# Two convolution layers on NCHW images: x and the result in row order through GpSimd, the intermediate through ScalarE

## The chip, the cores and the metric

One core of a Trainium2 chip runs the kernel. The metric is the device time of one execution in microseconds, as the median of several runs; beside it stands one execution that was profiled, with its own time. Three runs of the kernel before gave 4412.85, 4425.15 and 4429.07 us.

## The reference

x is float32 of shape (8 images, 8 channels, 1024 rows, 1024 columns). Two layers follow one another, each a group normalization without scale or shift (4 groups of 2 channels, over a whole image), a 3x3 convolution from 8 to 8 channels with padding 1 and bias, and the sum with the layer's input:

```python
x = x + _L0_conv_ref(_gn(x), L0_conv_weight, L0_conv_bias)
x = x + _L1_conv_ref(_gn(x), L1_conv_weight, L1_conv_bias)
return x
```

## The kernel before

**Tiles.** Two images (a pair) are worked on at once, image 0 on partitions 0 to 63 and image 1 on 64 to 127. On its 64 partitions an image has 8 input rows of 8 channels, and a matmul of 64 by 64 with a banded weight matrix makes 6 output rows of 8 channels from them; three shifts along the columns (the kw of the convolution) add up in PSUM. 8 rows in and 6 out are a band, two bands a unit (12 output rows), 85 units a window, and a last step of 4 rows with one band: 86 steps. A unit is 24 matmuls of 512 columns. Normalization is folded into weights and bias; the sum with the input is an identity in the weights.

**Windows.** A window is one layer of one pair. They run in the order layer 0 of pair 0, layer 0 of pair 1, layer 1 of pair 0, layer 0 of pair 2, layer 1 of pair 1, layer 0 of pair 3, layer 1 of pair 2, layer 1 of pair 3 (`WINDOWS`, L72). So the first, second, fourth and sixth window read x and store the intermediate (`mid` in DRAM), the others read `mid` and store the result. Before the first window the statistics of pair 0 are taken from a pass over x; those of the later pairs are loaded beside the first five windows, and those of the intermediate are taken by VectorE from the evicted tiles.

**Order in DRAM.** x and the result have channels outermost: two channels of an image lie 1024 x 1024 x 4 bytes, 4 MiB, apart. `mid` has rows outermost (row, then channel), so a unit's rows of one image lie in one run. The partitions of a tile of x are therefore in the order image, channel, row, those of a tile of `mid` in the order image, row, channel, and the bands of weights, the identities and `own_group` are made for either order.

**Queues.** SyncE issues the statistics loads (1 MiB each, 8 KB a partition, hardware queue 1). ScalarE issues the loads of the convolution (hardware queue 10): in `load`, a unit of x is two transfers, one a band, each of both images (128 partitions, 4 KB each, L446); a unit of `mid` is two transfers, one an image, each of both bands (64 partitions, 2 x 4 KB each, L465). GpSimd issues all stores (software queue 0): in `store`, a unit of `mid` is two transfers, one an image (96 partitions, L349), a unit of the result two transfers, one a band, each of both images (96 partitions, L361). In layer 0 the last step's x is loaded by one transfer an image with channels outermost (L453). Every transfer also posts small completion packets to a semaphore.

**Order of the work.** Each engine runs `in_order` over the 86 steps of each window. Tiles of the input are in a ring of 4 slots: when unit u has been convolved, its slot is loaded with unit u + 4. ScalarE's step waits for `conv_done`, evicts (in layer 0 both images, L428; in layer 1 one half, L436, while VectorE evicts the other, L657), and issues the load of unit u + 4; its sequencer issues that while the eviction runs. The load waits for the convolution alone, through the same queue. GpSimd's step waits for the eviction and issues the stores; at the end of a window it also writes the padding columns of the next window's first four slots (`write_pads`, L369). Eviction waits until the store of the unit four earlier has landed (`stored`), and VectorE's statistics of the intermediate (L633) have read it. TensorE waits for the input (`x_loaded`), and for the PSUM bank of two units earlier (`wait_for_bank`). Before the first load of a layer-1 window ScalarE waits until that pair's stores have landed (`wait_for_mid`).

At setup ScalarE loads the constants in 34 transfers (32 of them of weights, each with 8 rows outermost, L398 and L401) and the first 4 units of x; GpSimd makes the identities and `own_group`.

Of the kernel before, what the change touches and what calls it, by code (L numbers as in the profile page):

```python
# [10 lines left out]
P = 128  # L11
HALF = P // 2
CH = 8
# [84 lines left out]

class Unit:


    def __init__(self, win, b, k=0):
        self.win, self.b, self.k = win, b, k
        self.last = b == LAST
        self.n = k * RING + b
        self.bank = b % 2
        at = win.w * STEPS + b
        self.slot, self.turn = at % RING, k + at // RING
# [4 lines left out]
        self.out_turn = k + at // RING  # L113
# [25 lines left out]


def last_stores(w):

    return sum(2 if v.layer == 0 else LAST_ROWS for v in WINDOWS[:w])
# [19 lines left out]
def conv_preact_blocks(nc: bass.Bass, x: bass.AP, taps: bass.AP, bias_in: bass.AP,  # L163
# [5 lines left out]
    with ExitStack() as ctx:  # L169
# [18 lines left out]
        own_group = sb("own_group", [P, 2, BOTH])  # L188
# [29 lines left out]
        CONSTANTS = 9  # L218
        x_loaded = [sem(f"x_loaded{s}") for s in range(RING)]
        stored = [sem(f"stored{s}") for s in range(RING)]  # L220
        stored_last = sem("stored_last")
# [31 lines left out]
        def _(sp):  # L253
# [28 lines left out]
            for s in range(RING):  # L282
                sp.wait_ge(stored[s], 32 * len(range(s, len(WINDOWS) * UNITS, RING)))
            sp.wait_ge(stored_last, 16 * last_stores(len(WINDOWS)))


        @block.gpsimd
        def _(pool):
            pool.memset(ident0[:, :], 0.0)
            pool.memset(ident1[:, :, :], 0.0)  # L290
            pool.memset(own_group[:, :, :], 0.0)
# [3 lines left out]
            for i in range(2):  # L295
# [4 lines left out]
                    [[-1, ROWS_IN], [-ROWS_IN, CH]], ALU.is_equal, 0.0, 0, 1)  # L300
                for kind in range(3):
# [3 lines left out]
                        .rearrange("p (c t) -> p c t", t=ROWS_OUT)[:, :, 0:rows],  # L305
                        one[half, 0:CH * rows].rearrange("p (c t) -> p c t", t=rows),
                        [[-1, CH], [-CH, rows]], ALU.is_equal, 0.0, -CH * first, 1)
                last.then_inc(constants, 1)
            pool.wait_ge(constants, 3)
            pool.affine_select(own_group[:, 0], one[:, 0:BOTH], [[-2 * ROWS_IN, BOTH]], ALU.is_ge,  # L310
                               0.0, 0, 1).then_inc(constants, 1)
            pool.wait_ge(constants, 4)
            pool.affine_select(own_group[:, 0], own_group[:, 0], [[2 * ROWS_IN, BOTH]], ALU.is_ge,
                               0.0, 2 * ROWS_IN - 1, -1).then_inc(constants, 1)
            pool.wait_ge(constants, 5)
            pool.wait_ge(setup_loaded, SETUP)
            for i in range(2):
                half = slice(HALF * i, HALF * (i + 1))
                last = pool.tensor_scalar(own_group[half, 1, GROUPS * i:GROUPS * (i + 1)],
# [3 lines left out]
            pool.wait_ge(constants, 6)  # L323
# [5 lines left out]
            pool.wait_ge(constants, 7)  # L329
            pool.affine_select(mid_group[:, :, :], mid_group[:, :, :], [[0, 2], [0, GROUPS]],  # L330
                               ALU.is_ge, 0.0, -VALID, 1).then_inc(constants, 1)
            pool.wait_ge(constants, 8)
# [3 lines left out]

            def wait_for_result(unit):
                pool.wait_ge(evicted_a, unit.count + 1)
                pool.sem_inc(results_seen)
                if unit.win.layer == 1:  # L340
                    pool.wait_ge(evicted_v, unit.layer_count + 1)
                    pool.sem_inc(results_seen)

            def store(unit):
                win, slot = unit.win, unit.out_slot
                if win.layer == 0:
                    rows = LAST_ROWS * CH if unit.last else OUT_ROWS
                    for i in range(2):
                        pool.dma_start(mid[win.image + i, bass.ds(unit.n * OUT_ROWS, rows), :],  # L349
                                     out_tile[VALID:VALID + rows, slot, i]) \  # L350
                          .then_inc(stored_last if unit.last else stored[slot], 16)
                    return
                pair = out[win.image:win.image + 2].rearrange("n c r w -> (n c) r w")
                if unit.last:
                    for r in range(LAST_ROWS):
                        pool.dma_start(pair[:, LAST_ROW + r, :],  # L356
                                     out_tile[VALID + r:VALID + OUT_ROWS:ROWS_OUT, slot, 0]) \
                          .then_inc(stored_last, 16)
                    return
                for band in range(BANDS):  # L360
                    pool.dma_start(pair[:, bass.ds(unit.n * UNIT_ROWS + band * ROWS_OUT, ROWS_OUT), :],  # L361
                                 out_tile[VALID:VALID + OUT_ROWS, slot, band]) \
                      .then_inc(stored[slot], 16)

            def write_pads(unit):
                earlier = unit.before(RING)
                if earlier is not None:
                    pool.wait_ge(conv_done, earlier.count + 1)
                pool.tensor_copy(x_tile[:, unit.slot, :, 0:SIDE + 2:SIDE + 1],  # L369
                                 pad[:, unit.win.parity]).then_inc(pads_written, 1)  # L370
# [528 lines left out]
```

## Time and profile before

| What | Value |
|---|---|
| Runs | 4412.85, 4425.15, 4429.07 us (median 4425.15) |
| Profiled execution, its own time | 4422.72 us |
| Its span in the profile | 4420.7 us |
| Granted TensorE clock, mean | 0.968 |
| Chain of waits that ended last | TensorE 52%, DMA 39%, VectorE 3%, no wait seen 3% |
| DMA over the span | 1524.67 MB, 345 GB/s |

The profile is of one execution. Busy times are those of the engine's own instructions; issuing a DMA counts as busy on GpSimd only. The DMA share is the time that the packets of a queue took, as a share of 16 engines over the stretch: when the shares of all queues add up to 1, no engine of the 16 was ever free. The windows below start and end at the first matmul of each. In the table of stretches a row gives for each engine the busy time and the count of instructions, then the granted TensorE clock, the DMA share and the rate in GB/s.

### The profile page before, as it was taken

Reading aid. Unit: us, or ns where it says so; the run is one execution under the profiler, and the core shown is the slowest. Engines: PE = TensorE matmul, PEld = TensorE weight load, DVE = VectorE, ACT = ScalarE, POOL = GpSimd, SP = SyncE. Lnnn points to the kernel's source line nnn. Section 1 sums busy time; section 2 is a strip of 40 time slices with the busy share of each in tenths; the row PEclk is TensorE's granted clock in tenths of the full one; section 3 lists DMA queues with packets and bytes.
Section 4 is the critical chain, followed back from the end, with each engine's and each line's share of the span. In section 5 each row is a group of like instructions: output and inputs, shape, how many; then the busy total and the mean of one; then the engine's idle time right before and its main releaser. Section 6 shows DMA issues by size and latency. Waiting matters only on the chain.

```text
span 4420.7 us, 88413 instructions
## 1 busy us (share of the span) xinstructions
PE 3769.6 (85%) x33328; PEld 1521.6 (34%) x33328; DVE 2459.2 (56%) x3384; ACT 1499.5 (34%) x1389; POOL 713.8 (16%) x1441
## 2 busy tenths in 40 slices
PE   0187778988898888898889978799999999999998
PEld 0032223433333333343333333234443333453433
DVE  7866666555555555555555555554445444554444
ACT  0032223433333333333333333334443343433433
POOL 0011111111111111111111111111211111121111
PEclk9999999999999999999999999999999999999999
DMA  9899999999999999999999999999999999999999
GB/s 348 342 365 383 379 370 339 340 377 378 372 345 321 337 340 331 318 346 382 377 376 340 330 335 330 330 330 334 358 354 344 319 330 327 336 322 330 339 334 305
DMA packets 388575, 1524.67 MB, mean 345 GB/s; under 512 B 49376, under 2 KB 49504, under 8 KB 355680
## 3 DMA queue, kind: packets, MB, share of 16 engines
q10 hardware_dynamic: 198368, 717.45, 52.1%
q0 software_dynamic: 153216, 536.96, 31.8%
q1 hardware_dynamic: 36864, 268.45, 16.4%
q8 instruction: 94, 1.54, 0.2%
q14 instruction: 33, 0.27, 0.0%
HBM read 985.80 MB, written 536.87 MB: 344 GB/s over the span
## 4 chain that ended last, share of the span: by engine, by line
PE 52%; DMA 39%; DVE 3%; issue 3%; ACTq 2%; ACT 1%; DVEq 0%; POOL 0%; POOLq 0%; SPq 0%
PE conv L574 52%; DMA x_tile<-mid_dram 20%; DMA x_tile<-x_dram 18%; DVE bn_x L623 2%; DMA stat_tile<-x_dram 1%; ACTq L446 1%; DVE bn_mid L633 1%; ACTq L465 1%; ACT out_tile L428 0%; ACT out_tile L436 0%; DVEq L623 0%; DVE mv_x L662 0%; PE conv L549 0%; DVE bn_mid L786 0%; ACTq L413 0%
## 5 line engine op out<-in xcount | busy, mean ns | idle before, releaser
L574 PE MATMUL conv<-x_tile,wts 64*64 64x512 f32 x32832 | 3749.9, 607 | 438.3 <-issue 205.3
L574 PEld LDWEIGHTS conv<-x_tile,wts 64*64 64x64 f32 x32832 | 1499.3, 136 | 2670.0 <-issue 2607.9
L657 DVE TENSOR_SCALAR out_tile<-conv,bias 64x1024 f32<-64x1024 f32 x684 | 878.2, 1284 | 1002.2 <-PE conv L574 996.7
L633 DVE BATCH_NORM_STATS2 bn_mid<-out_tile 128x512 f32 (+1 forms) x1376 | 850.1, 681 | 913.8 <-ACT out_tile L428 879.4
L436 ACT ACTIVATE out_tile<-conv,bias 64x1024 f32<-64x1024 f32 x684 | 758.8, 1109 | 1329.0 <-PE conv L574 1324.6
L428 ACT ACTIVATE out_tile<-conv,bias 128x1024 f32<-128x1024 f32 x680 | 720.2, 1110 | 1358.0 <-PE conv L574 1358.0
L623 DVE BATCH_NORM_STATS2 bn_x<-stat_tile 128x512 f32 (+1 forms) x1024 | 630.5, 679 | 29.0 <-DMA stat_tile<-x_dram 26.2
L349 POOL DMA_DIRECT2D mid_dram<-out_tile x688 | 346.9, 506 | 1768.0 <-ACT out_tile L428 1653.3
L361 POOL DMA_DIRECT2D out_dram<-out_tile x680 | 348.5, 514 | 1722.8 <-DVE out_tile L657 1642.1
L504 PE MATMUL conv<-share,average 128*128 128x8 f32 x24 | 4.2, 271 | 201.2 <-DVE share L676 201.2
L504 PEld LDWEIGHTS conv<-share,average 128*128 128x128 f32 x24 | 3.5, 199 | 206.8 <-issue 206.8
L477 ACT ACTIVATE root<-var 128x8 f32<-128x8 f32 x8 | 1.7, 208 | 167.2 <-DVE var L720 167.0
L668 DVE BATCH_NORM_AGGREGATE mv_mid<-bn_mid 128x2 f32<-128x1020 f32 (+1 forms) x16 | 39.5, 2472 | 0.1
L369 POOL COPY x_tile<-pad 128x4 f32<-128x4 f32 x32 | 6.3, 202 | 163.5 <-DVE pad L747 163.5
L662 DVE BATCH_NORM_AGGREGATE mv_x<-bn_x 128x2 f32<-128x192 f32 x32 | 29.9, 984 | 0.3
L549 PEld LDWEIGHTS conv<-taken,band 64*64 64x64 f32 x384 | 16.5, 144 | 6.4 <-issue 4.0
L549 PE MATMUL conv<-taken,band 64*64 64x1 f32 x384 | 16.3, 201 | 2.3 <-DVE taken L745 2.3
L422 ACT ACTIVATE out_tile<-conv,bias 64x1024 f32<-64x1024 f32 x8 | 8.9, 1108 | 24.5 <-PE conv L574 24.5
L477 ACT ACT_TABLE_LOAD x1 | 1.3, 1283 | 35.2 <-issue 35.2
L356 POOL DMA_DIRECT2D out_dram<-out_tile x16 | 7.8, 495 | 10.4 <-DVE out_tile L657 10.4
L424 ACT ACTIVATE out_tile<-conv,bias 64x1024 f32<-64x1024 f32 x8 | 8.9, 1108 | 0.1
L553 PE MATMUL conv<-bias_col,ident 64*64 64x1 f32 x64 | 8.0, 193 | 0.0
(54 smaller groups left out, 66.8 us busy)
## 6 DMA issues: line engine op xcount, KB each, us to landing
x_tile<-x_dram ACTq DMA_DIRECT2D x680, 512.0 KB, 12.0
x_tile<-mid_dram ACTq DMA_DIRECT2D x680, 512.0 KB, 13.2
stat_tile<-x_dram SPq DMA_DIRECT2D x256, 1024.0 KB, 9.9
mid_dram<-out_tile POOLq DMA_DIRECT2D x680, 384.0 KB, 8.8
out_dram<-out_tile POOLq DMA_DIRECT2D x680, 384.0 KB, 9.3
x_tile<-x_dram ACTq DMA_DIRECT2D x8, 256.0 KB
x_tile<-mid_dram ACTq DMA_DIRECT2D x8, 256.0 KB
mid_dram<-out_tile POOLq DMA_DIRECT2D x8, 128.0 KB, 6.2
```

Of the source, the lines that this page charges most:

```text
L349: pool.dma_start(mid[win.image + i, bass.ds(unit.n * OUT_ROWS, rows), :], out_tile[VALID:VALID + rows, slot, i]) \
L361: pool.dma_start(pair[:, bass.ds(unit.n * UNIT_ROWS + band * ROWS_OUT, ROWS_OUT), :], out_tile[VALID:VALID + OUT_ROWS, slot, band]) \
L428: last = act.activation(out_tile[0:parts, slot, i], conv[0:parts, bank, i], ACT.Identity, bias=bias[0:parts, win.parity, edge, i:i + 1])
L436: last = act.activation(out_tile[0:HALF, slot, band], conv[half, bank, 0], ACT.Identity, bias=bias[half, win.parity, kind, 0:1])
L446: act.dma_start(x_tile[:, slot, band, 1:SIDE + 1], rows.rearrange("n c r w -> (n c) r w")) \
L465: act.dma_start(x_tile[half, slot, :, 1:SIDE + 1], both) \
L549: last = nc.tensor.matmul(to, band1[half, kind, kw, own] if layer else band0[half, kw, own], taken[half, :], start=(kw == 0), stop=(not la ...
L574: last = nc.tensor.matmul(conv[HALF * band:HALF * (band + 1), bank, i, c:c + BANK], weights(unit, i, band, kw), x_tile[HALF * i:HALF * (i ...
L623: last = dve.bn_stats(bn_x[:, bass.ds(t * STAT_PARTS + q, 1), :].rearrange("p a b -> p (a b)"), stat_tile[:, s, q * BANK:(q + 1) * BANK])
L633: last = dve.bn_stats(bn_mid[0:parts, unit.win.pair % 2, i, bass.ds(unit.n * 2 + h, 1), :] .rearrange("p a b -> p (a b)"), out_tile[0:part ...
L657: last = dve.tensor_scalar(out_tile[HALF:P, slot, band], conv[half, bank, 1], bias[half, win.parity, kind, 1:2], None, ALU.add)
L668: return dve.bn_aggr(mv_mid[:, region, i, :], bn_mid[:, of.pair % 2, i, first:end, :] .rearrange("p a b -> p (a b)"))
```

## The change

Loads and stores change queues by layer. In layer 0, x is loaded by GpSimd, right after the convolution of the unit four earlier (`wait_for_slot`, `load_x`), and ScalarE stores the intermediate after its own eviction (`store_mid`). In layer 1, ScalarE loads the intermediate as before (`load_mid`) and GpSimd stores the result (`store`). A unit of x is now four transfers, one for each band of each image: 64 partitions of 4 KB, in the order row, channel. A unit of the result is four transfers of 48 partitions in that order. The transfers of the intermediate keep their form. With row order everywhere, `own_group`, the identity of layer 0, the band of weights of layer 0 and the copy into `band1` are made in one order for both layers. Semaphores are now apart for the two layers (`mid_loaded`, `mid_stored`, `out_stored`), with counts worked out by `stores_through` and `loads_through`. GpSimd issues the first 16 transfers of x before it makes its constants.

```diff
+STORES = (2, 4)
+LOADS = (4, 2)
...
         @block.gpsimd
         def _(pool):
+            def wait_for_slot(unit):
+                pool.wait_ge(conv_done, unit.count + 1)
+                pool.sem_inc(results_seen)
+
+            def store(unit):
+                win, slot = unit.win, unit.out_slot
+                for i in range(2):
+                    own = VALID + CH * ROWS_OUT * i
+                    image = out[win.image + i]
...
+                    for band in range(BANDS):
+                        row = unit.n * UNIT_ROWS + band * ROWS_OUT
+                        pool.dma_start(image[:, bass.ds(row, ROWS_OUT), :]
+                                       .rearrange("c t w -> t c w"),
+                                       out_tile[own:own + CH * ROWS_OUT, slot, band]) \
+                            .then_inc(out_stored[slot], 16)
+
+            def load_x(unit):
+                win, slot = unit.win, unit.slot
+                for i in range(2):
+                    half = HALF * i
...
+                    for band in range(BANDS):
+                        rows = x[win.image + i, :, bass.ds(row_in(unit, band), ROWS_IN), :]
+                        pool.dma_start(x_tile[half:half + HALF, slot, band, 1:SIDE + 1],
+                                       rows.rearrange("c t w -> t c w")) \
+                            .then_inc(x_loaded[slot], 16)
+
+            for b in range(RING):
+                load_x(Unit(WINDOWS[0], b))
...
                 def step(unit, in_loop):
-                    wait_for_result(unit)
-                    store(unit)
+                    if win.layer == 1:
+                        wait_for_result(unit)
+                        store(unit)
                     following = unit.after(RING)
+                    if following is not None and following.win.layer == 0:
+                        wait_for_slot(unit)
+                        load_x(following)
...
-                if win.layer == 0 and not unit.last:
-                    for band in range(BANDS):
-                        rows = x[win.image:win.image + 2, :, bass.ds(row_in(unit, band), ROWS_IN), :]
-                        act.dma_start(x_tile[:, slot, band, 1:SIDE + 1],
-                                     rows.rearrange("n c r w -> (n c) r w")) \
-                          .then_inc(x_loaded[slot], 16)
-                    return
...
+            def store_mid(unit):
+                win, slot = unit.win, unit.out_slot
+                act.wait_ge(evicted_a, unit.count + 1)
+                rows = LAST_ROWS * CH if unit.last else OUT_ROWS
+                for i in range(2):
+                    act.dma_start(mid[win.image + i, bass.ds(unit.n * OUT_ROWS, rows), :],
+                                  out_tile[VALID:VALID + rows, slot, i]) \
+                        .then_inc(mid_stored_last if unit.last else mid_stored[slot], 16)
...
-            for b in range(RING):
-                load(Unit(WINDOWS[0], b))
             take_root(0)
...
                     evict(unit)
+                    if win.layer == 0:
+                        store_mid(unit)
                     following = unit.after(RING)
-                    if following is not None:
-                        if following.b == 0 and following.win.layer == 1:
+                    if following is not None and following.win.layer == 1:
+                        if following.b == 0:
                             wait_for_mid(following.win)
-                        load(following)
+                        load_mid(following)
...
-                pe.wait_ge(x_loaded[slot], (unit.turn + 1) * 32)
+                pe.wait_ge(loaded[win.layer][slot], 16 * unit.loads)
```

## Rows read from the trace of the kernel before

**Rows 1.** The page: busy time of the engines, and DMA share in 40 slices.

```profile
PE 3769.6 (85%) x33328; PEld 1521.6 (34%) x33328; DVE 2459.2 (56%) x3384; ACT 1499.5 (34%) x1389; POOL 713.8 (16%) x1441
...
DMA  9899999999999999999999999999999999999999
```

**Rows 2.** Stretches: the eight windows, in order.

```profile
209.20:824.30 615.10, 500.05 (x4184) 189.21 (x4186) 372.88 (x629) 184.61 (x175) 86.44 (x173) 0.94 0.99 358
824.30:1348.80 524.50, 468.65 (x4184) 193.95 (x4178) 302.74 (x510) 184.70 (x176) 87.45 (x176) 0.98 1.01 362
1348.80:1922.70 573.90, 487.12 (x4151) 188.67 (x4147) 312.62 (x336) 189.90 (x172) 88.90 (x176) 0.94 1.01 331
1922.70:2445.30 522.60, 474.17 (x4192) 187.17 (x4186) 300.48 (x507) 184.61 (x176) 88.44 (x178) 0.97 1.01 366
2445.30:3013.80 568.50, 483.80 (x4153) 186.07 (x4148) 312.65 (x336) 189.91 (x172) 88.88 (x176) 0.94 1.01 331
3013.80:3467.40 453.60, 449.14 (x4192) 188.19 (x4186) 224.40 (x380) 184.68 (x175) 88.45 (x178) 1.00 1.02 347
3467.40:3942.60 475.20, 452.57 (x4172) 195.15 (x4167) 237.20 (x213) 189.88 (x172) 88.90 (x176) 1.00 1.01 329
3942.60:4413.40 470.80, 450.34 (x4091) 189.57 (x4083) 219.57 (x172) 189.71 (x172) 89.24 (x175) 1.00 1.00 330
```

**Rows 3.** DMA queues in the first window: packets, MB, share of 16 engines.

```profile
q10 hardware_dynamic: 24288, 88.46, 42.9%
q0 software_dynamic: 18889, 66.35, 28.3%
q1 hardware_dynamic: 8928, 65.02, 28.0%
```

**Rows 4.** DMA queues in the second window.

```profile
q10 hardware_dynamic: 24554, 89.42, 50.9%
q0 software_dynamic: 19065, 66.86, 33.4%
q1 hardware_dynamic: 4608, 33.56, 17.0%
```

**Rows 5.** DMA queues in the third window.

```profile
q10 hardware_dynamic: 24513, 89.19, 52.3%
q0 software_dynamic: 19110, 67.05, 30.9%
q1 hardware_dynamic: 4608, 33.56, 17.3%
```

**Rows 6.** DMA queues in the sixth window.

```profile
q10 hardware_dynamic: 24737, 90.07, 63.4%
q0 software_dynamic: 19220, 67.29, 38.0%
```

**Rows 7.** DMA queue 10 in the seventh window.

```profile
q10 hardware_dynamic: 24532, 89.28, 63.9%
```

**Rows 8.** DMA queue 10 over the whole span.

```profile
q10 hardware_dynamic: 198368, 717.45, 52.1%
```

**Rows 9.** Stretches before the first window: x beside statistics loads, then statistics alone.

```profile
32.00:72.00 40.00, 0.00 (x0) 0.00 (x0) 19.51 (x32) 1.28 (x1) 1.11 (x6) 1.00 1.02 298
100.00:195.00 95.00, 0.00 (x0) 0.00 (x0) 94.51 (x153) 0.00 (x0) 0.00 (x0) 1.00 1.01 421
```

**Rows 10.** The page: GpSimd's store issues, and its pads with the wait before them.

```profile
L349 POOL DMA_DIRECT2D mid_dram<-out_tile x688 | 346.9, 506 | 1768.0 <-ACT out_tile L428 1653.3 <-issue 63.0 <-ACT out_tile L424 34.5
L361 POOL DMA_DIRECT2D out_dram<-out_tile x680 | 348.5, 514 | 1722.8 <-DVE out_tile L657 1642.1 <-issue 55.0
L369 POOL COPY x_tile<-pad 128x4 f32<-128x4 f32 x32 | 6.3, 202 | 163.5 <-DVE pad L747 163.5
```

**Rows 11.** ScalarE: its load issues of x by line (ns least, median, most), and its evictions.

```profile
L446 ACTq DMA_DIRECT2D x_tile<-x_dram x680: 543/552/6416, 24.2 to 3437.3; - x170
...
L428 ACT ACTIVATE out_tile<-conv,bias 128x1024 f32<-128x1024 f32 x680 | 720.2, 1110 | 1358.0 <-PE conv L574 1358.0
```

More of the change, by code:

```diff
@@ L96, in x_slot, with stores_through, loads_through, last_stores @@
     return j * win.x_each // RING
+LAST_STORES = (2, 2)
+STORES = (2, 4)
+LOADS = (4, 2)
+def stores_through(win, s, b=UNITS):
+    windows = [v for v in WINDOWS[:win.w] if v.layer == win.layer]
+    return STORES[win.layer] * (
+        sum((v.w * UNITS + c) % RING == s for v in windows for c in range(UNITS))
+        + sum((win.w * UNITS + c) % RING == s for c in range(min(b + 1, UNITS))))
+def loads_through(win, s, b):
+    windows = [v for v in WINDOWS[:win.w] if v.layer == win.layer]
+    return LOADS[win.layer] * (
+        sum((v.w * STEPS + c) % RING == s for v in windows for c in range(STEPS))
+        + sum((win.w * STEPS + c) % RING == s for c in range(b + 1)))
+def last_stores(win):
+    return LAST_STORES[win.layer] * (1 + same_layer_before(win))
 class Unit:
@@ L107, in __init__ @@
         at = win.w * STEPS + b
-        self.slot, self.turn = at % RING, k + at // RING
+        self.slot = at % RING
+        self.loads = LOADS[win.layer] * k + loads_through(win, self.slot, b)
         self.count = k * RING + at
@@ L289, in _, with write_pads @@
+            def write_pads(unit):
+                earlier = unit.before(RING)
+                if earlier is not None:
+                    pool.wait_ge(conv_done, earlier.count + 1)
+                pool.tensor_copy(x_tile[:, unit.slot, :, 0:SIDE + 2:SIDE + 1],
+                                 pad[:, unit.win.parity]).then_inc(pads_written, 1)
+            for b in range(RING):
+                load_x(Unit(WINDOWS[0], b))
             pool.memset(ident0[:, :], 0.0)
             pool.memset(ident1[:, :, :], 0.0)
-            pool.memset(own_group[:, :, :], 0.0)
+            pool.memset(own_group[:, :], 0.0)
@@ L322, in _ @@
             last.then_inc(constants, 1)
-            pool.wait_ge(constants, 6)
+            pool.wait_ge(constants, 4)
             for region, steps in ((0, UNITS), (1, 1)):
@@ L335, in _ @@
                                VALID + OUT_ROWS - 1, -1).then_inc(constants, 1)
[L337 to L351, printed above, removed]
-                    return
[L353 to L359, printed above, removed]
-                for band in range(BANDS):
[L361 to L370, printed above, removed]
             pool.wait_ge(pad_known, 1)
@@ new lines, in load_mid @@
+                    rows = mid[win.image + i, bass.ds(first * CH, HALF), :]
+                    step = row_in(unit, 1) - first if isinstance(unit.n, int) else ROWS_OUT
+                    both = bass.AP(rows.tensor, rows.offset,
+                                   [rows.ap[0], [step * CH * SIDE, BANDS], rows.ap[1]])
+                    act.dma_start(x_tile[half, slot, :, 1:SIDE + 1], both) \
+                        .then_inc(mid_loaded[slot], 16)
+            def store_mid(unit):
[6 more added lines that the diff above has]
+                        .then_inc(mid_stored_last if unit.last else mid_stored[slot], 16)
@@ L468, in wait_for_mid @@
             def wait_for_mid(win):
-                done = next(v.w for v in WINDOWS if v.layer == 0 and v.pair == win.pair) + 1
+                done = next(v for v in WINDOWS if v.layer == 0 and v.pair == win.pair)
                 for s in range(RING):
-                    act.wait_ge(stored[s], 32 * len(range(s, done * UNITS, RING)))
-                act.wait_ge(stored_last, 16 * last_stores(done))
+                    act.wait_ge(stored[0][s], 16 * stores_through(done, s))
+                act.wait_ge(stored_last[0], 16 * last_stores(done))
```

104 lines of the change are left out of this document (53 added, 51 removed).

## The prediction

> **What bounds the kernel now.** I read the page's busy shares and its slices first. TensorE is busy 85% of the span, while the 16 DMA engines are busy in nine tenths or more of every slice but one [rows 1]. Next comes the table of the eight windows [rows 2]: four convolve x (first, second, fourth, sixth), four convolve the intermediate. The DMA share is 0.99 to 1.02 in all eight, so the DMA engines are full. TensorE is as good as full only in the sixth (449.14 of 453.60 us) and waits in the first five. So a window's length is what its packets cost: the sum over its queues of packets times mean packet time, divided by 16 engines.
>
> That price comes from the DMA view of each window, as share x 16 x length / packets, the small completion packets counted in. The loads of the convolution are on queue 10:
> - x, first window: 0.429 x 16 x 615.1 us / 24288 = 173.8 ns [rows 3]; second 174.0 [rows 4]; sixth 186.0 [rows 6].
> - intermediate, third window: 0.523 x 16 x 573.9 / 24513 = 195.9 ns [rows 5]; seventh 198.0 [rows 7].
>
> The second and third windows carry the same work: the same packet counts within 0.3% on all three queues. Yet the third is 49.4 us longer, and its statistics loads (queue 1), whose code is the same, cost 344.7 ns against 309.6. Stores (queue 0) cost the same, 147.0 and 148.5 ns [rows 4, 5]. So something in the intermediate's windows makes loading dearer. Two things differ there: a load covers 64 partitions (one image) instead of 128, and the result is stored channel by channel, 4 MiB apart, instead of in one run. The change alters both sides of this, and the forecast hangs on which one pays.
>
> **The change part by part.**
>
> *x loads.* Two transfers of 128 partitions a unit become four of 64. The data packets stay 256 of 4 KB a unit. In partitions to a transfer the new load is like the intermediate's, and that is the nearest row, so I take its price. First window: (195.9 - 173.8) x 24288 / 16 = 33.5 us, and its statistics loads go with it, (344.7 - 308.7) x 8928 / 16 = 20.1 us. Second: 21.9 x 24554 / 16 = 33.6, and 35.1 x 4608 / 16 = 10.1. The fourth has the second's work: 43.7 again. Sixth, at the seventh's price: (198.0 - 186.0) x 24737 / 16 = 18.6. Sum: 53.6 + 43.7 + 43.7 + 18.6 = 160 us. Bounds: the lower end is the price of a store, 147 ns, which gives 27 x 24400 / 16 = 41 us back in three windows and 4 in the sixth, where TensorE has no more to give: -127 us. The upper end adds the same surcharge again to the windows of x: +320 us.
>
> *Result stores.* Two transfers of 96 partitions become four of 48. The row that is nearest is the store price, and it is the same for the two orders in DRAM (147.0 and 148.5 ns), so I take zero. If 48 partitions make a store dearer as 64 seem to make a load: 22 x 19110 / 16 = 26 us a window, 105 us over four. If the stores' order is what makes loads dear, it gives back 134 us (first rival).
>
> *Completion packets.* Two transfers more a unit post 32 packets more; 688 x 32 = 22016. In the sixth window stores take 0.380 x 16 x 453.6 = 2758 us for 16428 data packets and 2792 small ones [rows 6]; at the fastest rate in the trace, 421 GB/s [rows 9], a 4 KB packet takes 155.7 ns, which leaves at most 72 ns for a small one. Bounds: 0 to 22016 x 72 / 16 = 99 us. I take zero, as the sixth window's loads also stand above 155.7 with few small packets among them: the excess looks like contention.
>
> *GpSimd.* It issues four transfers a unit in place of two, at 506 to 514 ns [rows 10]: 2.06 us of a unit's 5.3 to 7.2 us (453.60 / 86 to 615.10 / 86). In the last four units ahead of the fourth and sixth window it issues four stores and then four loads, 4.1 us of 6.6. Behind its new wait on the convolution stand only that unit's loads and pads. Without this cover (a unit under 2.1 us) it would bound; none is near. Before the start it issues 16 loads, 8.2 us, within its 163.5 us of waiting for the first pads [rows 10].
>
> *ScalarE.* Its two issues a unit stay two, at 552 ns [rows 11], but the stores now wait for its own two evictions of 1110 ns: 2.2 + 1.1 = 3.3 us, in a unit of 5.3 or more. The next eviction queues behind them and still comes in time; TensorE, which waits for the bank two units later, has nearly two units. Zero; without the cover, up to 1.1 us a unit. The load of x leaves ScalarE's queue for GpSimd's, and is issued at the end of the same convolution as before; its last quarter some 1 us later. With DMA queues full for a whole window that costs nothing. Weights and identity in another row order have the same shapes: zero.
>
> **Sum:** 160 us on the profiled execution's 4422.7 us; the median of the runs is 2.4 us above that, so 4425 + 160 = **4585 us**.
>
> **The rivals.**
>
> *It gets faster: the order in DRAM pays.* Channels of x and of the result lie 4 MiB apart. If stores to 16 such places at once are what makes loads dear, then with rows outermost the third and fifth window fall to the second's and fourth's length (49.4 + 45.9 us), the seventh and eighth to the sixth's, where TensorE stands (21.6 + 17.2) [rows 2]: -134 us, **4291 us** with x as it is, and up to 127 us less if x loads gain too. For it: statistics loads alone move 421 GB/s, but 298 GB/s while the first loads of x run beside them [rows 9]. Against it: x, read with that pitch, is cheaper than the intermediate, read in one run; and a store with the pitch costs what one without it costs. The Trainium skill bears on this ("DMA: Bandwidth & Descriptors", Latency and other measured facts): copies whose rows lie 4 MiB apart fell to about half the rate, which padding restored; by it the sum would be about 4164 us, with both gains. By that rule the windows of x would be the dear ones, and the trace has them at 347 to 366 GB/s against 329 to 331 [rows 2].
>
> *Nothing moves.* 64 partitions cost no more than 128, the intermediate's price is its own, and new orders give nothing: 4425 us. Against it: the DMA engines have no slack in which a change of price could hide.
>
> *Stores pay as well:* 160 + 105 us, 4690 us.
>
> *Far slower: few engines.* The new transfers have 8 and 6 rows as their outermost dimension, the old ones 16 or 96. Queue 10 counts 198368 packets [rows 8]. Its data are 2 x (340 x 256 + 4 x 128) = 175104 plus 1024 at setup, which leaves 22240 completions for 1410 transfers: 16 each would be 22560, and the 320 missing are 8 for each of the 40 transfers whose outermost dimension is 8 (32 of weights, 8 of a window's last x rows). So on that queue such a transfer runs on 8 engines. If GpSimd's did, and always on the same ones, x loads would cost twice and result stores 16/6 as much on their engines. Sixth window: 24737 x 186.0 / 8 = 575, with 172 us of stores on every engine 747 us instead of 454. In the second it is 24554 x 174.0 / 8 = 534, with 264 us of stores and statistics 798 instead of 525; in the seventh the stores take 2837 / 6 = 473 (the third window's), with 304 us of loads 777 instead of 475. Some 290 us a window is near 2300 us, **6700 us**. It decides wherever the engines are not taken in turn. The Trainium skill ("DMA: Bandwidth & Descriptors", Why a DMA increments its semaphore by 16 and not by 1) has the rule that the engines number the largest divisor, up to 16, of both outermost sizes, with GpSimd's taken in turn; the count on queue 10 agrees with its first half, and no row shows the second.
>
> **How the numbers follow.** Forecast 0.40; order in DRAM pays 0.31; nothing moves 0.13; stores pay as well 0.11; few engines 0.05. About 0.5% is what a measurement of this kernel can tell from no change. That gives faster 0.31, same 0.13, slower 0.56. The range runs from 4270 us, which takes in the first rival without a gain on x, to 4750 us, which takes in dearer stores and part of the completion packets; left out are the rest of the first rival (0.13) and few engines (0.05). The forecast's own range is 4500 to 4690.
>
> **What would show it.** Right: queue 0's packets in the windows of x, then loads, at 190 to 200 ns; first, second, fourth and sixth window near 669, 568, 566 and 472 us; the others within 2%; stores of the result still near 148 ns; GpSimd near 1400 us busy. Wrong: the third and fifth window at 520 us (order in DRAM pays); windows of x below 500 us; DMA share well under 1 with loads landing late (few engines). If TensorE's waits move to ScalarE's evictions, the cover that I named for its stores was too thin.

## The result and the profile after

The changed kernel took 4944 us (median of 10 runs, 4914 to 4994) against 4425: a ratio of 1.118 (95% interval 1.114 to 1.121). Slower, as forecast, but by 519 us where 160 were forecast, and outside the range.

The page of the changed kernel: busy times, packets, and the two queues that changed.

```profile
PE 3898.9 (79%) x33328; PEld 1494.2 (30%) x33328; DVE 2460.0 (50%) x3384; ACT 1499.6 (30%) x1389; POOL 1519.9 (31%) x2799
...
DMA packets 608547, 1525.58 MB, mean 309 GB/s; under 512 B 269344, under 2 KB 269472, under 8 KB 575648
...
q0 software_dynamic: 395136, 628.02, 45.3%
q10 hardware_dynamic: 176416, 627.27, 40.9%
```

The same bytes move at 309 GB/s where it was 345, and there are 220 thousand more packets under 512 B. The count on GpSimd's queue 0 suggests what they are: it issues 2 x 1360 transfers and 24 of last steps, and 395136 / 2744 = 144 exactly. (e1 and e2 below, which change one half each, give 144 for the transfers of x alone and for those of the result alone.) So a transfer posts 144 packets whether it has 64, 48 or 32 data packets. 144 is 16 x 9: 8 packets and a completion on each engine. With 8 data packets an engine, 64 fill 8 engines, 48 fill 6 and 32 fill 4; each of the other engines then gets 8 small packets without data, called fillers here. So I read that the transfers of x run on 8 engines and those of the result on 6, and that 198144 fillers are posted. The trace's packet records agree in number: queue 0 has 242048 packets of 4 bytes, which is 198144 and 16 completions for each of 2744 transfers.

The eight windows of the changed kernel, columns as in [rows 2]:

```profile
218.30:898.30 680.00, 511.80 (x4162) 186.93 (x4166) 372.89 (x629) 182.56 (x173) 185.77 (x343) 0.87 1.01 322
898.30:1519.40 621.10, 498.13 (x4190) 191.63 (x4188) 302.97 (x510) 184.67 (x175) 181.66 (x337) 0.93 1.03 307
1519.40:2151.50 632.10, 492.04 (x4150) 184.31 (x4144) 312.85 (x336) 192.03 (x174) 195.84 (x354) 0.89 1.03 301
2151.50:2779.50 628.00, 504.79 (x4180) 190.55 (x4182) 300.53 (x506) 182.56 (x173) 182.94 (x340) 0.92 1.03 304
2779.50:3414.90 635.40, 501.97 (x4156) 187.26 (x4151) 312.83 (x336) 192.03 (x174) 196.28 (x356) 0.90 1.03 296
3414.90:3936.70 521.80, 467.85 (x4194) 181.76 (x4198) 224.36 (x378) 182.56 (x173) 182.88 (x340) 0.99 1.03 302
3936.70:4439.50 502.80, 461.75 (x4170) 185.60 (x4165) 236.15 (x212) 190.92 (x173) 189.02 (x342) 0.98 1.04 311
4439.50:4937.60 498.10, 456.81 (x4104) 182.62 (x4098) 220.66 (x172) 190.77 (x172) 191.01 (x345) 0.99 1.04 313
```

All eight grew, and the DMA engines are full in all: the windows of x by 65, 97, 105 and 68 us, 335 together; the others by 58, 67, 28 and 27, 180 together. The queues of the second window, then of the third:

```profile
q0 software_dynamic: 48460, 87.82, 54.4%
q10 hardware_dynamic: 19674, 69.10, 30.1%
q1 hardware_dynamic: 4608, 33.56, 18.5%
...
q10 hardware_dynamic: 24426, 88.73, 51.5%
q0 software_dynamic: 49169, 67.67, 34.8%
q1 hardware_dynamic: 4608, 33.56, 16.5%
```

Statistics loads, whose form is the old one, cost 0.185 x 16 x 621.1 / 4608 = 399 ns in the second window, 310 before [rows 4]; stores of the intermediate cost 152 ns, 147 before. In the third window loads of the intermediate, unchanged as well, cost 213 ns against 196 [rows 5]. So the new transfers make the loads of other queues dearer. The waits of the changed kernel (engine, line, for whom: us, times, longest), and last a line of the kernel before:

```profile
ACT out_tile L484 <- DMA out_dram<-out_tile: 1145.4, 242, 14.1
DVE out_tile L703 <- DMA out_dram<-out_tile: 913.5, 223, 12.1
...
PE conv L620 <- DVE out_tile L703: 303.6, 110, 10.8
...
PE conv L620 <- DMA x_tile<-x_dram: 219.9, 103, 10.9
...
PE conv L620 <- DMA x_tile<-mid_dram: 24.4, 13, 4.5
```

```profile
PE conv L574 <- DMA x_tile<-mid_dram: 119.8, 73, 5.4
```

In layer 1 the evictions now wait for a slot whose store has not landed, and TensorE waits for the evictions, while its waits for loads of the intermediate fell from 119.8 to 24.4 us. There the place where full DMA engines show has moved from loads to stores.

### The profile page after: what moved, and what is told of

It is laid out like the page before. It is cut to its first block, busy times and chain, and to the rows that moved or that the text cites. A ratio compares the mean times of both kernels' runs of the same rounds, so it can differ in the third digit from the quotient of the medians.

```text
span 4944.6 us, 91739 instructions
## 1 busy us (share of the span) xinstructions
PE 3898.9 (79%) x33328; PEld 1494.2 (30%) x33328; DVE 2460.0 (50%) x3384; ACT 1499.6 (30%) x1389; POOL 1519.9 (31%) x2799
## 3 DMA queue, kind: packets, MB, share of 16 engines
q0 software_dynamic: 395136, 628.02, 45.3%
## 4 chain that ended last, share of the span: by engine, by line
DMA 55%; PE 24%; issue 11%; DVE 6%; POOL 1%; ACT 1%; POOLq 1%; DVEq 0%; ACTq 0%; SPq 0%
DMA out_dram<-out_tile 31%; PE conv L620 24%; DMA x_tile<-x_dram 23%; DVE out_tile L703 3%; DVE bn_x L669 2%; DMA stat_tile<-x_dram 1%; POOL out_dram L342 1%; ACT out_tile L476 1%; DVE bn_mid L679 1%; POOL x_tile L361 0%; ACTq L502 0%; DVEq L669 0%; POOLq L342 0%; POOLq L361 0%; DVE mv_x L708 0%
## 5 line engine op out<-in xcount | busy, mean ns | idle before, releaser
L620 PE MATMUL conv<-x_tile,wts 64*64 64x512 f32 x32832 | 3879.3, 623 | 823.6 <-DVE out_tile L703 303.6
L620 PEld LDWEIGHTS conv<-x_tile,wts 64*64 64x64 f32 x32832 | 1472.3, 140 | 3210.8 <-issue 3153.5
L361 POOL DMA_DIRECT2D x_tile<-x_dram x1360 | 740.3, 550 | 1642.2 <-PE conv L620 1561.4
L342 POOL DMA_DIRECT2D out_dram<-out_tile x1360 | 756.2, 558 | 1495.1 <-DVE out_tile L703 1324.1
L353 POOL DMA_DIRECT2D x_tile<-x_dram x16 | 9.2, 580 | 24.0 <-PE conv L620 23.8
```

Of the source, the lines that this page charges most:

```text
L342: pool.dma_start(image[:, bass.ds(row, ROWS_OUT), :] .rearrange("c t w -> t c w"), out_tile[own:own + CH * ROWS_OUT, slot, band]) \
L353: pool.dma_start(x_tile[half + CH * r:half + CH * (r + ROWS_IN // 2), slot, 0, 1:SIDE + 1], x[win.image + i, :, LAST_IN + r:LAST_IN + r + ...
L361: pool.dma_start(x_tile[half:half + HALF, slot, band, 1:SIDE + 1], rows.rearrange("c t w -> t c w")) \
L620: last = nc.tensor.matmul(conv[HALF * band:HALF * (band + 1), bank, i, c:c + BANK], weights(unit, i, band, kw), x_tile[HALF * i:HALF * (i ...
```

## The experiments

The kernels ran in groups on different chips. In each row "before" is the median of the kernel before on the same chip, and the differences below are taken from it. Most rows are medians of two runs. The edits are shown in part, without the ends of the calls (`.then_inc(...)`).

| Kernel | us | before | Ratio (95%) |
|---|---|---|---|
| e1 x alone | 4750 | 4417 | 1.079 (1.072 to 1.085) |
| e2 result alone | 4583 | 4417 | 1.041 (1.034 to 1.047) |
| e3 band first | 4789 | 4417 | 1.087 (1.080 to 1.095) |
| e4 queues alone | 4424 | 4417 | 1.003 (1.001 to 1.005) |
| e5 channel order, split | 4750 | 4428 | 1.072 (1.069 to 1.076) |
| e6 runs of 64 | 4501 | 4428 | 1.016 (1.008 to 1.024) |
| e7 one row of 64 planes | 4867 | 4428 | 1.099 (1.091 to 1.106) |
| e8 intermediate as x | 4572 | 4428 | 1.032 (1.029 to 1.035) |
| e9 17 words | 4454 | 4402 | 1.012 (1.006 to 1.018) |
| e10 result in runs of 96 | 4288 | 4402 | 0.974 (0.968 to 0.979) |
| e11 runs of 128 | 4257 | 4402 | 0.967 (0.961 to 0.972) |
| e12 result in runs of 48 | 4279 | 4402 | 0.972 (0.966 to 0.977) |
| e13 64 on 8 engines | 4740 | 4417 | 1.075 (1.064 to 1.086) |
| e14 128 on 8 engines | 4689 | 4417 | 1.063 (1.055 to 1.071) |
| e15 result, 48 on 6 engines | 4560 | 4417 | 1.034 (1.027 to 1.041) |
| e16 intermediate, pitch 1023 | 4451 | 4417 | 1.008 (1.004 to 1.012) |
| e17 words, 16 engines | 4405 | 4523 | 0.974 (0.970 to 0.979) |
| e18 words, 8 engines | 4435 | 4523 | 0.981 (0.973 to 0.989) |

**The halves of the change (e1 to e4).** e1 is the changed kernel with the old `store` and its band order:

```diff
-                    for band in range(BANDS):
...
-                        pool.dma_start(image[:, bass.ds(row, ROWS_OUT), :]
-                                       .rearrange("c t w -> t c w"),
-                                       out_tile[own:own + CH * ROWS_OUT, slot, band]) \
...
+                for band in range(BANDS):
+                    pool.dma_start(pair[:, bass.ds(unit.n * UNIT_ROWS + band * ROWS_OUT, ROWS_OUT), :],
+                                   out_tile[VALID:VALID + OUT_ROWS, slot, band]) \
```

> The change for x alone: x in row order, four transfers a unit through GpSimd, the intermediate stored by ScalarE; the result stored as before (two transfers of 96 partitions, channel order). In the profile of the changed kernel the four windows of x grew by some 365 us in sum, those of the intermediate by some 170. If the two halves of the change act each in its own windows (both theories, few engines and order in DRAM): near 4790 us, with the windows of the intermediate back at their old lengths. If the windows are coupled through the queues: above 4850 or below 4700.

e2 is the reverse: the new `store`, with the old loads of x through ScalarE and the stores of the intermediate through GpSimd.

```diff
-                        pool.dma_start(x_tile[half:half + HALF, slot, band, 1:SIDE + 1],
-                                       rows.rearrange("c t w -> t c w")) \
...
+                    act.dma_start(x_tile[:, slot, band, 1:SIDE + 1],
+                                  rows.rearrange("n c r w -> (n c) r w")) \
```

> The change for the result alone: row order, four transfers of 48 partitions a unit through GpSimd; x loaded by ScalarE in two transfers of 128 partitions and the intermediate stored by GpSimd, as before. Acting in its own windows: near 4595 us (4425 + 170), the windows of x unchanged. If the order of the result in DRAM was what made loads dear there (the first rival): below 4425. If x in row order was what made the intermediate's windows longer: 4425.

They took 333 and 166 us more than their runs of before, 499 of the 519 us together. Each half acts in its own windows. The second and third window of e1, then of e2:

```profile
897.50:1508.50 611.00, 493.28 (x4188) 193.07 (x4184) 302.89 (x510) 184.66 (x175) 181.87 (x337) 0.93 1.03 312
1508.50:2081.60 573.10, 478.11 (x4149) 188.84 (x4143) 311.66 (x336) 191.03 (x174) 92.82 (x182) 0.96 1.01 331
```

```profile
828.50:1351.70 523.20, 467.50 (x4180) 192.47 (x4176) 302.70 (x510) 184.56 (x175) 87.45 (x176) 0.98 1.01 364
1351.70:1974.80 623.10, 498.90 (x4162) 181.41 (x4160) 311.51 (x335) 190.91 (x173) 189.99 (x345) 0.90 1.03 306
```

The windows that a half leaves alone have the lengths of the kernel before (573.90 and 524.50 us). e3 changes the turn of the four loads:

```diff
-                    for band in range(BANDS):
+                if unit.last:
+                    return
+                for band in range(BANDS):
+                    for i in range(2):
+                        half = HALF * i
```

> The changed kernel with the four loads of a unit issued band by band instead of image by image (the last step's x is left as four transfers in no order: it is not loaded, so the last 4 rows come out wrong). Each transfer writes the same partitions from the same rows, with the same packets. Theory of collisions: two transfers in a row run on the two sets of 8 engines; image by image all 16 engines write one image's 64 partitions at once, band by band one set writes image 0 and the other image 1, so packets of x get cheaper: windows of x down by 100 us or more in sum, near 4800 us. Theory of the order in DRAM, and theory of filler packets: no change, 4944 within 1%.

(Its remark on the last step is mistaken: that step is loaded as in the changed kernel.) It posts the same packets, with the same 395136 on queue 0, and takes 372 us more than its runs of before where the changed kernel takes 519: 147 us less. Its second and sixth window:

```profile
867.70:1449.40 581.70, 489.38 (x4188) 196.01 (x4184) 302.55 (x510) 184.82 (x175) 182.27 (x337) 0.94 1.02 327
...
3285.20:3768.50 483.30, 460.62 (x4190) 183.19 (x4194) 224.20 (x378) 182.70 (x173) 183.00 (x339) 1.00 1.02 327
```

They are 39 us shorter each, so what two neighbouring transfers touch at the same time is part of the price. The edit moves both ends. In the changed kernel a transfer and the next write the same half of the partitions and read overlapping rows of one image; in e3 they write different halves and read different images. Which end pays is not shown. e4 has the new queues and no new form:

```diff
-                    act.dma_start(x_tile[:, slot, band, 1:SIDE + 1], ...)
+                    pool.dma_start(x_tile[:, slot, band, 1:SIDE + 1], ...)
```

> The queues of the change alone: x through GpSimd, the intermediate stored by ScalarE, but every transfer in its old form (x two of 128 partitions in channel order, the result two of 96 in channel order). If the form of the transfers costs (few engines, or order): 4425 within 1%. If GpSimd's queue is itself the dearer one for loads: x packets near 240 ns there and 4700 us or more.

It took 7 us more than its runs of before, 0.3%. So GpSimd's queue and ScalarE's stores behind its own evictions cost next to nothing.

**Order, pitch and partitions (e5 to e8, e10 to e12, e16).** Three words are needed here. A run is a stretch of rows that follow one another in DRAM. A plane is one channel of one image, 4 MiB. The pitch is the distance in DRAM from one place of a transfer to the next. e5 keeps the split and drops the row order:

```diff
-                                       rows.rearrange("c t w -> t c w"))
+                                       rows)
```

> The kernel with x alone changed (4750 us), but x kept in channel order: four transfers a unit of 64 partitions, 8 channels outermost, each channel's 8 rows one run of 32 KB; result as before. Such a transfer again runs on 8 engines with 64 filler packets, and each engine writes 8 neighbouring partitions; only the order in DRAM is the old one. If the order in DRAM costs: back near 4425 us. If the few engines, their fillers and their neighbouring partitions cost: near 4750 us.

The time is that of e1, so on 8 engines either order costs the same. e6, e11 and e7 load other rows of x, in runs of 64 or 128 rows, or one row of all planes:

```diff
+                        pool.dma_start(x_tile[half:half + HALF, slot, band, 1:SIDE + 1],
+                                       image[bass.ds(row_in(unit, band) * CH, HALF), :])              # e6
+                    pool.dma_start(x_tile[:, slot, i, 1:SIDE + 1], image[bass.ds(row_in(unit) * CH, P), :])  # e11
+                        pool.dma_start(x_tile[half:half + HALF, slot, band, 1:SIDE + 1],
+                                       planes[:, bass.ds(row_in(unit, band) + i, 1), :])              # e7
```

> The kernel with x alone changed (4750 us), but each transfer of 64 partitions reads 64 rows that lie in one run of x (they are other rows of the image, so the result is not the convolution of x). Its outermost dimension is 64: all 16 engines, 4 partitions each, no fillers. Same partitions, same bytes, same queue. If fillers and few engines cost: near 4425 us, or near 4585 us if 64 partitions to a transfer cost as my forecast had it. If writing one image's partitions at a time is what costs: near 4750 us.

> As the run of 64 partitions (4500 us), but two transfers of 128 partitions a unit, each 128 rows that lie in one run of an image (so not the convolution of x). Beside that kernel only the number of partitions differs; beside the one with the queues alone changed (4424 us) only the places in DRAM. If 64 partitions cost (half of my term): 4424 us or less, since there is no pitch either. If partitions do not matter: 4500 us.

> As the last, but each transfer reads one row of all 64 planes of x, 4 MiB apart (8 images by 8 channels, so again not the convolution of x): all 16 engines, no fillers, and every packet of a transfer 4 MiB from the next. Beside the run in one piece this shows the price of the 4 MiB pitch alone. If the pitch costs (the page's rule): well above it, 300 us or more. If not: within 1% of it.

Beside their runs of before e11 takes 145 us less, e6 73 more and e7 439 more. So 64 partitions to a transfer instead of 128 cost 218 us (e6 less e11). Places 4 MiB apart cost 152 us at 128 partitions (e4 less e11; 16 planes of 8 rows) and 366 at 64 (e7 less e6; 64 planes of one row). e8 and e16 load the intermediate in the form of x, the second with planes 1023 rows apart:

```diff
+                    source = mid.rearrange("n (c h) w -> n c h w", c=CH) if win.layer else x      # e8
+                            rows = bass.AP(rows.tensor, rows.offset,
+                                           [[(SIDE - 1) * SIDE, 2 * CH], [SIDE, ROWS_IN], rows.ap[1]])  # e16
```

> The kernel before, with the intermediate loaded in the form of x: two transfers a unit, one a band, 128 partitions of 16 planes 4 MiB apart (the intermediate is not stored so, so layer 1 works on other rows of it and the result differs). My forecast's reason for the dear loads of the intermediate, 64 partitions to a transfer: the third, fifth, seventh and eighth window fall to the lengths of the second, fourth and sixth, -134 us, near 4290 us. If the stores of the result in channel order are the reason: no change, 4425 us.

> As the intermediate loaded in the form of x (4572 us), but with 1023 rows between planes in place of 1024: a pitch of 4 MiB less 4 KB (again other rows of the intermediate, so the result differs). If it is the power of two that makes places 4 MiB apart dear: below 4425, near 4300 us. If any places that far apart are dear: 4572 us.

e8 takes 144 us more, not 134 less: planes cost more there than 64 partitions do. A pitch 4 KB smaller takes 110 of it back (e16, 34 us more than before). The Trainium skill ("DMA: Bandwidth & Descriptors", Latency and other measured facts) has 4 KiB of padding restoring the full rate of copies at that pitch. This case agrees for the most part: 4 KB less gave back 110 of 144 us. e10 and e12 store the result in runs, of 96 and 48 rows:

```diff
+                    pool.dma_start(image[win.image + i, bass.ds(unit.n * OUT_ROWS, rows), :],
+                                   out_tile[first:first + rows, slot, 0 if unit.last else i])          # e10
+                        pool.dma_start(image[bass.ds(row * CH, CH * ROWS_OUT), :],
+                                       out_tile[own:own + CH * ROWS_OUT, slot, band])                  # e12
```

> The kernel before, with the result stored in runs of 96 rows, in the form of the intermediate (the rows of the result come out at other places, so the output is not the reference's). Loads are as before. If 16 places 4 MiB apart at once are what makes loads dear in those windows (my first rival): the third, fifth, seventh and eighth window fall to the lengths of the others, -134 us, near 4290 us. If not: 4425 within 1%.

> The kernel with the result alone changed (4583 us), but each of the four transfers of 48 partitions goes into one run of 48 rows (other places of the result, so not the reference's output). Outermost dimension 48: all 16 engines with 3 partitions each, no fillers. If the 6 engines and their 80 fillers cost the 160 us: 4425 us or below. If 48 partitions to a transfer cost: near 4530 us.

e10 is 114 us faster than its runs of before, where the first rival had 134 for this part. Its third window, and that window's queues:

```profile
1346.80:1882.00 535.20, 465.29 (x4160) 189.27 (x4156) 311.54 (x335) 190.93 (x173) 87.46 (x176) 0.98 1.03 357
...
q10 hardware_dynamic: 24692, 89.86, 52.1%
q0 software_dynamic: 19156, 67.19, 34.0%
q1 hardware_dynamic: 4608, 33.56, 16.4%
```

In 535.2 us that is 180.7 ns a load (195.9 before), 304.8 a statistics load (344.7), 152.0 a store (148.5): the stores got no cheaper, the loads beside them did. 48 partitions to a store are as good as 96 (e12, 124 us faster than before).

**Few engines (e13 to e15, and e9, e17, e18).** These kernels read or write short runs with small gaps between them. That makes the outermost dimension 8, 8 or 6 and leaves all places close together in DRAM:

```diff
+                        apart = bass.AP(rows.tensor, rows.offset,
+                                        [[2 * CH * SIDE, ROWS_IN], [SIDE, CH], rows.ap[1]])       # e13, beside e6
+                    apart = bass.AP(rows.tensor, rows.offset,
+                                    [[17 * SIDE, 8], [SIDE, 16], rows.ap[1]])                     # e14, beside e11
+                        apart = bass.AP(rows.tensor, rows.offset,
+                                        [[2 * CH * SIDE, ROWS_OUT], [SIDE, CH], rows.ap[1]])      # e15, beside e12
```

> As the run of 64 partitions (4500 us), but the 64 rows are 8 groups of 8 with 8 rows left out between them, so the outermost dimension is 8: 8 engines, 64 fillers a transfer, 8 neighbouring partitions an engine (other rows of x, so not its convolution). All is close together in DRAM. If few engines and fillers cost: 4600 us or more, and what is then missing to x alone changed (4750) is the pitch. If they do not: 4500 us, and the pitch of row order is the rest.

> As the runs of 128 partitions (4257 us), but 8 groups of 16 rows with a row left out between them: outermost dimension 8, 8 engines, 128 fillers a transfer and 256 a unit, as many as x has in the changed kernel (other rows of x, so not its convolution). If fillers cost: 4257 plus 60 us by their records, or more. If an engine's 16 neighbouring partitions collide as well: 4400 or more. If nothing of this costs: 4257 us.

> As the result in runs of 48 (4279 us), but each transfer is 6 groups of 8 rows with 8 rows left out between them, which the other band's transfer fills: outermost dimension 6, 6 engines, 80 fillers, as in the changed kernel, but all close together in DRAM (other places of the result, so not the reference's output). If the 6 engines and fillers are the result's 160 us and more: near 4583 us. If the 4 MiB between the packets of an engine are: near 4300 us.

Beside their runs of before e13 takes 323, e14 272 and e15 143 us more, where e6, e11 and e12, their neighbours on 16 engines, stand at +73, -145 and -124. So few engines cost 250, 417 and 267 us, without any pitch of 4 MiB. With 8 engines x costs the same in short runs (e13, +323) as in row order (e1, +333): the pitch that counts on 16 engines hardly counts there. This does not say that row order would be cheap on 16 engines. e7, on 16 engines with 64 planes, takes 439 us more than before, and the row order of the change was not run on 16 engines. Second window and queues of e11, then of e14:

```profile
756.30:1242.80 486.50, 455.04 (x4188) 195.36 (x4184) 302.65 (x510) 184.82 (x175) 88.90 (x171) 1.00 1.00 391
...
q0 software_dynamic: 23948, 87.12, 47.1%
...
q1 hardware_dynamic: 4608, 33.56, 16.5%
```

```profile
893.20:1485.50 592.30, 492.17 (x4190) 194.46 (x4188) 302.71 (x510) 184.68 (x175) 96.82 (x171) 0.93 1.02 322
...
q0 software_dynamic: 45314, 87.58, 52.6%
...
q1 hardware_dynamic: 4608, 33.56, 17.7%
```

Statistics loads went from 278.7 to 364.0 ns, by 31%, though they carry no fillers. The packets of queue 0 took 4985 us of engine time where they took 3666. The trace's packet records split these 1319 us. The data packets (4096 bytes, some 21.3 thousand) went from 171.3 to 222.3 ns each, 1103 us. The 4-byte packets went from 2680 to 23956, at 9.8 ns each, 211 us. So fillers are the smaller part of the price. In the whole changed kernel the 4-byte packets of queue 0 take 11.6 ns each. Shared out over 16 engines that is 175 us, against 13 us before: 162 us more, beside 470 us more for the data packets of queues 0, 10 and 1. (The DMA shares above 1.00 say that records overlap, so the two add up to more than the 519 us.) What fillers cost the kernel beyond their records no run of its own shows: three kernels meant to price them did not. e9 adds a transfer of 17 words, e17 and e18 add four of 64 x 16 bytes:

```diff
+                pool.dma_start(probe[0:1, slot, 0:2 * PROBE:2], x[0, 0, 0:1, 0:2 * PROBE:2], ...)   # e9
+                for j in range(4):
+                    pool.dma_start(probe[:, slot, j, :], words)                                      # e17; e18 with 8 groups of 8
```

> The kernel with the queues alone changed (4424 us), and in the windows of x one more transfer a unit through GpSimd: 17 single words of x into a scratch tile, which nobody reads. 17 is prime, so it runs on one engine, and if the small packets of the changed kernel are fillers, as many on each idle engine as the busy ones have data, it posts 15 x 17 = 255 of them, close to the 256 that a unit of x has in the changed kernel. Theory that fillers cost about what their records show, 11 ns each on 16 engines: 344 x 255 x 11 / 16 = 60 us, with the 17 words on top, 4480 to 4520 us. Theory that they cost nothing: 4424 to 4440. Theory that they are most of the 325 us: 4650 or more.

> The runs of 128 partitions (4257 us, other rows of x), and in the windows of x four more small transfers a unit through GpSimd: 16 bytes of each of 64 rows into a scratch tile that nobody reads. Outermost dimension 64: 16 engines, no fillers, 64 small data packets and 16 completions each. The control for the next kernel: 4300 to 4400 us.

> As the last, but the 64 rows are 8 groups of 8 apart, so each small transfer runs on 8 engines and posts 64 fillers: 256 a unit, as many as x has in the changed kernel, while the loads of x stay whole runs on 16 engines. If the fillers themselves are the cost of few engines: 400 us above the control. If they cost what their records show, 11 ns each: 60 us above it. If nothing: the same within 1%, and the cost lies with the data packets.

By the counts on queue 0 in e9 and e4, (186752 - 175744) / 344, e9's transfers posted 32 packets each: 16 completions and 16 packets of 8 bytes, not the 255 fillers that one engine was expected to bring. Beside its runs of before it takes 52 us more, and e4 takes 7 more. e17 and e18 posted the same number, 219264 on queue 0, since small rows share packets. The packet sizes differ: a small transfer is 16 packets of 64 bytes in e17, and 8 of 128 and 8 of 32 bytes in e18, as 8 engines with data and 8 with fillers would give. The 30 us between the two are little more than the 26 between e18's own two runs (4423 and 4448), so they settle nothing.

## Why the prediction missed

- **What bounds the kernel**: held. A window's length is the price of its packets; the DMA share is 1.01 to 1.04 in all eight after.
- **x loads**: the step that failed. I took the price by partitions to a transfer from the intermediate's row, 160 us. The windows of x grew by 335 us (e1: 333). What the step left out is that the new transfers also run on 8 engines: e13, on 8 engines without the pitch, gives 323 us, and e5, on 8 engines in channel order, 322. The row that I read was also dear for another reason. With the result stored in runs (e10), the intermediate's loads, still 64 partitions to a transfer, fall from 195.9 to 180.7 ns. Partitions do count in loads of x (e6 beside e11, 218 us), so that this size lies near my 160 is luck.
- **Result stores**: taken at zero, since their own price was the same in two orders. They cost 166 us (e2), and 6 engines alone, without the pitch, cost 143 (e15). The upper end that I had, 105 us, was too low as well. The windows of the intermediate, which I had within 2%, grew by 6 to 12%.
- **Far slower rival**: it had the mechanism, few engines, and was wrong in its size and condition. The engines are not always the same ones: x on one set of 8 would make the second window 798 us, and it is 621. The fault was to let engines taken in turn cost nothing: on few engines and without the pitch, x and the result cost 323 and 143 us (e13, e15), 466 of the 519. By the Trainium skill's rule ("DMA: Bandwidth & Descriptors", Why a DMA increments its semaphore by 16 and not by 1) GpSimd's transfers take their engines in turn. The counts of 144 agree with 8, 6 and 4 engines, and a DMA share of 1.01 to 1.04 with the turn.
- **First rival**: right about the kernel before, wrong about the change. Results 4 MiB apart make the loads beside them dear (e10), and I argued against it from the stores' own price. But the result keeps its channels outermost in DRAM, so storing it in row order leaves each packet of a transfer 4 MiB from the next.
- **Completion packets**: I foresaw 22016 more, and 220 thousand came, 198144 of them fillers. I took zero; by their records the small packets of queue 0 take 162 us more, shared out over 16 engines. They are part of the two terms above.
- **GpSimd and ScalarE**: the covers held (e4). TensorE's waits did move to evictions, but to VectorE's in layer 1, which wait for stores of the result, not to those behind ScalarE's stores. An issue took 550 to 558 ns instead of 506 to 514, so GpSimd is busy 1520 us, not 1400:

```profile
L361 POOL DMA_DIRECT2D x_tile<-x_dram x1360 | 740.3, 550 | 1642.2 <-PE conv L620 1561.4
L342 POOL DMA_DIRECT2D out_dram<-out_tile x1360 | 756.2, 558 | 1495.1 <-DVE out_tile L703 1324.1
```

Why data packets grow dear on few engines stays open. With 8 engines each one has 8 partitions of a transfer of x to write (16 in e14), neighbours if they are dealt out in order, and e3, which sends neighbouring transfers to different images, gains 147 us. So collisions between the engines are likely, where they write or where they read; no run separates the two. Giving each engine other partitions was not tried.

## What to carry to other kernels

Read a transfer's outermost dimension before its order or its queue. Here transfers with 8 or 6 places outermost ran on so many engines, by the count of packets on the queue (144 to a transfer of 64), and cost 250 to 417 us more than their neighbours with 48, 64 or 128. A price taken from a neighbouring row holds only if that row shares all that can set it: engines, partitions and pitch, not one of them. Prices of packets do not simply add: a pitch of 4 MiB cost 366 us on 16 engines (e7 less e6, 64 planes) and 10 on 8 (e1 less e13, 8 planes). And a store that is no dearer itself can make the loads beside it dear.

## What the runs showed that I had not expected

With runs of 128 partitions on 16 engines (e11) the second window moved 391 GB/s, statistics loads and stores beside the loads of x, where 362 before had looked like full engines. A DMA share of 1.00 says that engines are never free, not that packets run at their best price. And stores of the result in 16 places 4 MiB apart cost 148 ns like any other, while the loads beside them rose from 181 to 196 ns.
